# Attention's shift written into the score bank by ScalarE in 22 of 32 steps, in place of a product of ones

### What is the reference?

```python
def _L0_conv_ref(x, Wq, bq, Wk, bk):
    ...
    xf = x.reshape(n, c, L)                       # L = 4096, c = 128
    q = jnp.einsum('dc,ncl->ndl', Wq, xf) + bq[None, :, None]
    k = jnp.einsum('dc,ncl->ndl', Wk, xf) + bk[None, :, None]
    v = k
    scores = jnp.einsum('ncl,ncm->nlm', q, k) / jnp.sqrt(jnp.float32(c))
    attn = jax.nn.softmax(scores, axis=-1)
    right = jnp.einsum('nlm,ncm->nlc', attn, v)
    out = xf.transpose(0, 2, 1) + right
    return out.reshape(n, c, h, w)

# layer 3: 3x3 deformable convolution: four bilinear corners at each of nine sampled points
val = corner(y0, x0) + corner(y0, x0 + 1) + corner(y0 + 1, x0) + corner(y0 + 1, x0 + 1)
out = jnp.einsum('bckhw,ock->bohw', val * mask[:, None], weight)   # then batch norm, relu

# --- layers ---
x = x + _L0_conv_ref(_gn(x), ...)
x = x + _L1_conv_ref(_gn(x), ...)
x = x + _L2_conv_ref(_gn(x), ...)
x = x + _L3_conv_ref(_gn(x), ...)
```

### Which lines change?

In images 1 to 3, a step whose number in its chunk is 2 or more and isn't 3 modulo 4 (22 of 32) has no product of ones. ScalarE instead copies an image of the shift (128 x 512, made once for each chunk by a product of ones and a copy into the second half of `xst`) into the score bank, at the end of its step at for step at + 2, after the exponent that frees the bank and the sampling work of that step. The scores wait for that copy, and their three products accumulate onto it. The other steps and image 0 keep their form.

```diff
@@ -45,7 +45,15 @@
 X_COPY, X_ROWS, X_SUM = 10, 12, 13
 Q_NEXT, SHIFT = 18, 28
 LEAD, LEAD_FIRST = 6, 10
-SHIFT_FIRST, IMAGE = 24, 27
+SHIFT_FIRST, IMAGE_FIRST, IMAGE = 24, 27, 30
+
+
+def shifted_by_matmul(st):
+
+    return st < 2 or st % 4 == 3
+
+
+PRELOADS = NCH * sum(not shifted_by_matmul(st) for st in range(T))
 STATS_AT = {-5: (0, 1), -4: (2, 3), -3: (4, 5), -2: (6,), -1: (7,)}
 
 
...
@@ -260,6 +269,10 @@
                     return j
             return None
 
+        def preloads(n, at):
+
+            return PRELOADS * (n - 1) + sum(not shifted_by_matmul(b % T) for b in range(at + 1))
+
         def not_first(n):
             return not (isinstance(n, int) and n == 0)
 
...
@@ -518,16 +531,13 @@
                     last = nc.tensor.transpose(dst[0:2, t * 128:(t + 1) * 128], mhl[:, t, :], identb[:])
                 last.then_inc(s["sh_ps"], 1)
 
-            def image_of_shift(i):
-                pe.wait_ge(s["m_rdy"], i + 1)
+            def image_of_shift(n, i):
+                pe.wait_ge(s["m_rdy"], NCH * n + i + 1)
                 mm(AUX, ones2[:], m2[:, i % 2, :], start=True, stop=True).then_inc(s["si_ps"], 1)
 
             def input_rows(n, i):
                 pe.wait_ge(s["xst_rdy"], NCH * n + i + 1)
-                if n:
-                    pe.wait_ge(s["m_rdy"], NCH * n + i + 1)
-                else:
-                    pe.wait_ge(s["si_rdy"], i + 1)
+                pe.wait_ge(s["si_rdy"], NCH * n + i + 1)
                 for t in range(TB):
                     last = nc.tensor.transpose(AUX[:, t * 128:(t + 1) * 128], xst[:, 0, t * 128:(t + 1) * 128],
                                                ident[:])
...
@@ -539,14 +549,21 @@
                     pe.wait_ge(s["kl_rdy"], NCH * (n + 1))
                 if st == 0:
                     pe.wait_ge(s["m_rdy"], NCH * n + i + 1)
-                if at >= ST_RING:
+                by_matmul = shifted_by_matmul(st)
+                if not by_matmul:
+                    pe.wait_ge(s["pre_rdy"], preloads(n, at))
+                elif at >= ST_RING:
                     pe.wait_ge(s["exp_done"], STEPS * n + at + 1 - ST_RING)
                 tile = slice(st * 128, (st + 1) * 128)
                 bank = ST[at % ST_RING]
-                mm(bank, kh[:, tile], cols(qh, i % Q_RING), start=True, stop=False)
-                mm(bank, kh[:, tile], cols(ql, i % Q_RING), start=False, stop=False)
-                mm(bank, kl[:, tile], cols(qh, i % Q_RING), start=False, stop=False)
-                mm(bank, ones2[:], m2[:, i % 2, :], start=False, stop=True).then_inc(s["st_rdy"], 1)
+                mm(bank, kh[:, tile], cols(qh, i % Q_RING), start=by_matmul, stop=False, skip_group_check=not by_matmul)
+                mm(bank, kh[:, tile], cols(ql, i % Q_RING), start=False, stop=False,
+                   skip_group_check=not by_matmul)
+                last = mm(bank, kl[:, tile], cols(qh, i % Q_RING), start=False, stop=not by_matmul,
+                          skip_group_check=not by_matmul)
+                if by_matmul:
+                    last = mm(bank, ones2[:], m2[:, i % 2, :], start=False, stop=True)
+                last.then_inc(s["st_rdy"], 1)
 
             def first_scores(at):
 
...
@@ -622,13 +639,9 @@
                 for at in range(T, T + 2):
                     max_scores(n, at)
                 shift_rows(n, 0)
-                if dcn:
-                    scores(n, 0)
-                    scores(n, 1)
-                else:
-                    for at in range(3):
-                        first_scores(at)
-                    image_of_shift(0)
+                for at in range(2 if dcn else 3):
+                    (scores(n, at) if dcn else first_scores(at))
+                image_of_shift(n, 0)
                 lead = LEAD if dcn else LEAD_FIRST
                 for at in range(T + 2, T + lead):
                     max_scores(n, at)
...
@@ -648,8 +661,8 @@
                         q_project(n, i + 2)
                     if r == (SHIFT if dcn else SHIFT_FIRST) and i + 1 < NCH:
                         shift_rows(n, i + 1)
-                    if not dcn and r == IMAGE and i + 1 < NCH:
-                        image_of_shift(i + 1)
+                    if r == (IMAGE if dcn else IMAGE_FIRST) and i + 1 < NCH:
+                        image_of_shift(n, i + 1)
                     if dcn:
                         for part in range(3):
                             j = tile_at(at, 11 + part)
...
@@ -919,9 +932,19 @@
                     act.wait_ge(s["vt_ps"], NCH * (n + 1))
                 A(as_rows(xst[:, 0, :]), rows(i), ACT.Copy).then_inc(s["xst_rdy"], 1)
 
-            def image_copy(i):
-                act.wait_ge(s["si_ps"], i + 1)
-                A(shift_image[:, i % 2, :], AUX, ACT.Copy).then_inc(s["si_rdy"], 1)
+            def image_copy(n, i):
+                act.wait_ge(s["si_ps"], NCH * n + i + 1)
+                if n and i == 0:
+                    act.wait_ge(s["kl_rdy"], NCH * (n + 1))
+                A(block_image if n else shift_image[:, i % 2, :], AUX, ACT.Copy).then_inc(s["si_rdy"], 1)
+
+            def preload(n, at):
+
+                if at < STEPS and not shifted_by_matmul(at % T):
+                    act.wait_ge(s["exp_done"], STEPS * n + at + 1 - ST_RING)
+                    if at % T == 2:
+                        act.wait_ge(s["si_rdy"], NCH * n + at // T + 1)
+                    A(ST[at % ST_RING], block_image, ACT.Copy).then_inc(s["pre_rdy"], 1)
 
             def exponent(n, at):
                 if n:
...
@@ -992,10 +1015,14 @@
                 q_evacuate(n, 1)
                 shift_copy(n, 0)
                 if not dcn:
-                    image_copy(0)
+                    image_copy(n, 0)
                 for at in range(STEPS):
                     i, r = at // T, at % T
                     exponent(n, at)
+                    if dcn and at == 0:
+                        image_copy(n, 0)
+                    if dcn and r == IMAGE + 1 and i + 1 < NCH:
+                        image_copy(n, i + 1)
                     if r == 2 and i:
                         values_evacuate(n, i - 1)
                     if r == X_COPY:
...
@@ -1004,8 +1031,8 @@
                         q_evacuate(n, i + 2)
                     if r == (SHIFT + 2 if dcn else SHIFT_FIRST + 1) and i + 1 < NCH:
                         shift_copy(n, i + 1)
-                    if not dcn and r == IMAGE + 1 and i + 1 < NCH:
-                        image_copy(i + 1)
+                    if not dcn and r == IMAGE_FIRST + 1 and i + 1 < NCH:
+                        image_copy(n, i + 1)
                     if dcn:
                         for part in range(3):
                             j = tile_at(at, 13 + part)
...
@@ -1017,6 +1044,7 @@
                             j = tile_at(at, 4 + part)
                             if j is not None:
                                 second_corner(n - 1, j, part)
+                        preload(n, at + 2)
                         j = tile_at(at, 18)
                         if j is not None:
                             dcn_result(n - 1, j)
```

More of the change, by code:

```diff
@@ L173, in build @@
         shift_image = slots[:, 10:12, :]
+        block_image = xst[:, 1, :]
         FULL = C - C // NCH
@@ L281, in build @@
             "k_ps k_rdy kh_rdy kl_rdy vt_ps vt_rdy c0_rdy ql_rdy xh_zero xh_rdy xl_rdy offw_rdy "
-            "q_ps q_rdy mx_ps mx_red mh_rdy sh_ps m_rdy si_ps si_rdy sh_add "
+            "q_ps q_rdy mx_ps mx_red mh_rdy sh_ps m_rdy si_ps si_rdy sh_add pre_rdy "
             "st_rdy exp_done pl_v pl_p pv_done xst_rdy xft_ps xs_done xres_in o_evac ob_done r_out r_in "
```

### What does the profiler show before the change?

How to read it: one execution, slowest core, us unless ns; L and a number is a source line. 1 busy time by engine, 2 the same in 40 slices (tenths; PEclk the granted TensorE clock), 3 DMA queues, 4 the chain that set the end, 5 groups by cost and what they waited for, 6 DMA issues and landing times.

```text
span 4003.3 us, 81548 instructions
## 1 busy us (share of the span) xinstructions
PE 3510.7 (88%) x30003; PEld 2206.6 (55%) x30003; DVE 3277.9 (82%) x6755; ACT 1950.6 (49%) x4385; POOL 2432.9 (61%) x2656
## 2 busy tenths in 40 slices
PE   4999988989999998989999998989999998893455
PEld 1666633447777753337777763345777673343444
DVE  5999877679999967769999968859999987855666
ACT  2444423346666742346666652345666663232333
POOL 3455552458887743438888844438887855236775
PEclk9999999999999999989999999999999999995656
DMA  1000102155555412065555521045554530237775
GB/s 51 9 12 12 28 18 52 65 158 149 152 156 147 142 39 51 1 177 153 151 149 156 150 71 39 14 132 151 156 154 144 154 100 21 48 85 206 222 217 175
DMA packets 219946, 427.01 MB, mean 107 GB/s; under 512 B 27825, under 2 KB 126540, under 8 KB 217512
## 3 DMA queue, kind: packets, MB, share of 16 engines
q0 software_dynamic: 92160, 302.06, 26.2%
q1 hardware_dynamic: 127346, 119.80, 10.4%
q10 hardware_dynamic: 54, 0.01, 0.0%
HBM read 340.97 MB, written 60.71 MB: 100 GB/s over the span
## 4 chain that ended last, share of the span: by engine, by line
DVE 30%; PE 29%; POOL 8%; issue 7%; DVEq 3%; ACT 2%; SPq 2%; POOLq 0%; DMA 0%; ACTq 0%
DVE val L1302 9%; DVE mxc L1265 6%; DVE xl L1325 5%; PE bank L723 4%; PE bank L580 4%; POOL G L1765 3%; DVE val L1312 3%; PE bank L446 2%; PE bank L603 2%; DVE G L1456 2%; POOL reg L1765 2%; PE bank L546 1%; POOL x_cur L1765 1%; PE bank L549 1%; PE bank L548 1%
## 5 line engine op out<-in xcount | busy, mean ns | idle before, releaser
L1776 POOL TENSOR_TENSOR xl<-pt 128x192 bf16<-128x192 f32 (+1 forms) x1024 | 688.0, 673 | 419.1 <-ACT pt L933 204.7
L933 ACT ACTIVATE pt<-bank 128x512 f32<-128x512 f32 x1024 | 608.2, 594 | 577.5 <-PE bank L549 344.9
L1765 POOL DMA_INDIRECT G<-patch_table,idx x576 | 591.0, 1026 | 164.6 <-issue 114.5
L580 PEld LDWEIGHTS bank<-vt,pt 128*128 128x128 bf16 x8192 | 548.9, 98 | 242.5 <-ACT pt L933 3.9
L1265 DVE TENSOR_REDUCE mxc<-bank 128x1 f32<-128x512 f32 x896 | 608.0, 680 | 32.5 <-PE bank L507 30.6
L580 PE MATMUL bank<-vt,pt 128*128 128x129 bf16 (+1 forms) x8192 | 633.2, 220 | 1.1 <-ACT osb L941 1.1
L1325 DVE TENSOR_TENSOR xl<-pt 128x320 bf16<-128x320 f32 (+1 forms) x1024 | 506.9, 495 | 64.7 <-PE bank L580 47.6
L580 PE MATMUL bank<-vt,xl 128*128 128x129 bf16 x4096 | 401.3, 221 | 13.7 <-DVE xl L1325 13.4
L507 PE MATMUL bank<-reg,qh 128*128 128x512 bf16 x896 | 342.9, 384 | 12.7 <-DVE mxc L1265 9.0
L1501 DVE SCALAR_TENSOR_TENSOR G<-xn,vec,G 128x512 f32<-128x512 f32 x384 | 305.1, 832 | 24.8 <-issue 20.4
L1302 DVE SCALAR_TENSOR_TENSOR val<-G,w,val 128x128 f32<-128x128 f32 x864 | 320.3, 422 | 5.1 <-issue 0.9
(11 more groups left out here) (293 smaller groups left out, 7167.8 us busy)
## 6 DMA issues: line engine op xcount, KB each, us to landing
patch_table<-valt SPq DMA_DIRECT2D x64, 512.0 KB, 7.2
G<-patch_table,idx POOLq DMA_INDIRECT x576
x_cur<-in_x SPq DMA_DIRECT2D x4, 2048.0 KB, 8.9
xl<-in_x SPq DMA_DIRECT2D x32, 256.0 KB
attn_out<-ob SPq DMA_DIRECT2D x32, 256.0 KB, 2.6
x_store<-x_cur SPq DMA_DIRECT2D x4, 2048.0 KB, 6.5
xr<-x_store SPq DMA_DIRECT2D x32, 256.0 KB, 5.0
out<-fo SPq DMA_DIRECT2D x32, 256.0 KB
```

What stands on the lines that cost most here:

```text
L580: last = mm(O[t // 2][:, c0:c0 + width], image[:, at % ring, t * 128:(t + 1) * 128], vhl[:, values, st, 0:width], start=(st == 0 and part ...
L933: A(pt[:, at % PT_RING, :], ST[at % ST_RING] if n else ST_FIRST[at % 3], ACT.Exp, scale=SCALE).then_inc(s["exp_done"], 1)
L1765: g.indirect_dma_start(out=patches(j, k), out_offset=None, in_=table[:], in_offset=bass.IndirectOffsetOnAxis(ap=idx[:, j * K1 + k:j * K1 + ...
L1776: g.tensor_tensor(pl[:, at % PL_RING, 0:stop], pt[:, at % PT_RING, 0:stop], ph[:, at % PT_RING, 0:stop], ALU.subtract).then_inc(s["pl_p"], 1)
```

### How long did it take before?

| | |
|---|---|
| median of 3 runs | 4008.55 us (4006.12 to 4013.09) |
| span of the profiled execution | 4003.3 us |
| TensorE busy | 3510.7 us (88%) |
| VectorE busy | 3277.9 us (82%) |
| GpSimd busy | 2432.9 us (61%) |
| ScalarE busy | 1950.6 us (49%) |
| chain that ended last | VectorE 30%, TensorE 29%, GpSimd 8%, issue 7% |

### What happened to the run time?

New time over old: 0.9975, so close to no change.

The changed kernel takes 3999.15 us (median of 10 runs, 3994.36 to 4003.65) against 4008.53 us (10 runs): 9.4 us less, a ratio of 0.9975 with a 95% interval of 0.9967 to 0.9984. A second comparison, made with the last experiment, gave 4003.08 against 4006.33 us, ratio 0.9990 (0.9979 to 1.0000). The two give 9 and 3 us; all 22 runs of the changed kernel against all 66 of the kernel before have medians of 4002.1 and 4007.3 us. The profiled run is one of the longer ones: its span is 4001.9 us against 4003.3 us, and so it can't show the 9 us as a whole.

A forecast was written before the change was run, and what follows sets the result against it. The prediction took TensorE and VectorE to limit each other where attention runs beside sampling, VectorE slightly more. A gain of 25 us less 10 us for ScalarE's copies made 15 us less, 3994 us, range 3965 to 4025.

The forecast's parts named there:

- The gain of 25 us: Attention beside sampling: TensorE loses 116 us of products while VectorE keeps all its work, so only 25 us are gained.
- bounds of 8 and 56 us: Attention beside sampling: VectorE's waits for TensorE, 8 us over all, and its idle time, 56 us, enclose the gain.
- 1,790 us for three stretches: Attention beside sampling in three images: 256 steps each at 2.33 us a step, about 1,790 us.
- The charge of 10 us for ScalarE's copies: ScalarE's in-order queue: copies delay the next exponent in crowded steps, but ScalarE has slack, so 10 us are lost.
- the 86% that were forecast: ScalarE in attention beside sampling: 528 added copies, 312 us in all, raise its busy share from 68% to about 86%.
- the window of the prediction: A 200 us stretch of attention beside sampling, with TensorE busy 193.7, VectorE 193.8 and ScalarE 136.7 us.
- The 24 products and copies for the images of the shift: Small added products and copies that make the images of the shift, said to have cover elsewhere and charged nothing.
- The sum, 15 us: Whole kernel: 25 us of gain less 10 us for ScalarE's copies, so 15 us less, 3994 us.
- The way to the other side: ScalarE stays behind after crowded steps: half a microsecond in 96 tiles, 48 us lost, 4032 us; slower given 0.25.

The follow-up runs named there:

- the last experiment: Copies and missing product only in the last chunk of images 1 to 3, without unused images of the shift, against the kernel before: 4003.49 against 4006.33 us.

### Why was the prediction nearly right, and which term was mis-sized?

The main cause of the outcome: the change frees TensorE of 116 us (an estimate: 528 products at 0.22 us), but in seven of the eight query chunks VectorE is as full as TensorE (97% each) and makes up most of the chain of work that ended last, so most of the relief is hidden; it shows in the last chunk of each image, where no maxima are taken, VectorE is 71% busy and the chain is TensorE's alone. There the chunk falls from 58.0 to 53.9 us, 12.6 us over three images. In the other chunks ScalarE's copies take back what the relief gives, or more: over three images these take 1537.4 us before, 1527.6 us with the product left out and no copy, 1559.3 us with the copies and the product kept, and 1545.6 and 1539.0 us in two traces of the changed kernel. With the change in the last chunk alone the kernel took 4003.5 us, with the full change beside it 4003.1 us, against 4006.3 us before; with the change in the first seven chunks alone it took 4012.4 against 4008.4 us.

- **The gain of 25 us, since VectorE keeps all its work whatever TensorE is freed of.** Right in size. With the product left out and no copy in its place the kernel took 3983.6 us, 24.8 us less than before. That VectorE held the steps was shown from the other side too: halving its maxima gave 53 us while TensorE kept all its work. The 25 us were a choice between bounds of 8 and 56 us, so that they came out to the us is luck. The place was missed: the prediction spread the gain over all steps, from a window inside the first chunks, and counted 1,790 us for three stretches that take 1,712 us. Its upper bound of 56 us, VectorE's idle time, was too small for the same reason: in image 1 alone VectorE idled 32 us, 16.6 of them in the last chunk. Of the relief without copies, 17.4 us came from the last chunks and 9.8 us from the other seven.
- **The charge of 10 us for ScalarE's copies.** This is the term that was mis-sized. With the copies made and the product of ones kept as well the kernel took 4028.0 us, 19.6 us more than the 4008.4 us before; and the changed kernel gains 15 us less than the one with the product left out and no copy (9.4 against 24.8 us), 22 us less by the second comparison (3.3 us). The copy itself took what was taken for it (594 ns, 314 us in all), and ScalarE got less busy than the 86% that were forecast: 80% in the window of the prediction, and from 69% to 81% in the first seven chunks of image 1. The mechanism that was named, a copy that delays the next exponent and the scores that wait for it, is seen in the trace and was priced too low. From 860 to 3320 us GpSimd's low parts waited 123.5 us for exponents (40.5 us before), and TensorE's products waited 21.7 us and its weight loads 54.6 us for copies, which didn't exist before. That this place in ScalarE's order is what costs the 20 us is read from these waits: no run put the copy elsewhere. Over three images the copies made the first seven chunks 22 us longer where the product was kept, and the last chunk no longer (172.9 against 174.4 us); where the product was gone they made the last chunk 4.7 us longer (161.7 against 157.0 us).
- **The 24 products and copies for the images of the shift, put at nothing.** Open. They are part of the 19.6 us. The change in the last chunk alone took 4007.6 us (4008.4 before) with all 24 and 4003.5 us (4006.3 before) with the three that it uses, which the noise doesn't tell apart.
- **The sum, 15 us.** 24.8 us of relief less 19.6 us for the copies, each measured by itself, is 5 us; measured were 9.4 and 3.3 us. 3994 us was forecast, 3999 and 4003 us measured.
- **The way to the other side: ScalarE stays behind after its crowded steps, 48 us lost, 4032 us in all.** The copies cost 20 us instead of 48 us, and didn't outweigh the relief.

That one brake is behind another showed when VectorE was relieved by halved maxima: the change was then worth 15.5 us (3951.2 to 3935.6 us), and the product left out without copies 31 us (3920.1 us), far from 116 us. So VectorE's maxima alone don't account for what is hidden. GpSimd idles only 1.4 us in 200 before its low parts there, against 19.3 us in the kernel before, and in chunks 0 to 6 of image 1 TensorE waits 15.8 us for it; that it is the bound there is read from the waits.

The Trainium skill, Perfetto Trace Analysis, "Identifying the Most-Contended Engine", takes the engine with the highest occupancy as the one to improve, and has TensorE's headroom judged by its weight loads or its rate of arithmetic, since its matmul busy share is no good measure. The trace agrees: in chunks 0 to 6 of image 1 TensorE's products and VectorE are both busy 97%, TensorE's weight loads 71% (361.9 of 511.7 us), and it was VectorE that paid: taking half of its maxima from it gave 53 us, taking 116 us from TensorE gave 25 us.

The Trainium skill, ScalarE: Activation LUTs, "Step-by-step: what each stage is for", says that ScalarE reaches PSUM faster than SBUF as a destination. The trace of the changed kernel agrees for data that come from SBUF. Three copies of 128 x 512 on ScalarE, 1150 to 1350 us, the numbers being busy us and mean ns:

```profile
L947 ACT ACTIVATE bank<-xst 128x512 f32<-128x512 f32 x57 | 33.9, 595 | 0.0
...
L933 ACT ACTIVATE xst<-xn 128x512 f32<-128x512 f32 x3 | 1.9, 634 | 0.0
...
L939 ACT ACTIVATE xst<-bank 128x512 f32<-128x512 f32 x3 | 1.8, 597 | 7.4 <-PE bank L536 7.4
```

From SBUF into a bank it took 595 ns, from SBUF to SBUF 634 ns (this one reads rows of a padded image), and from a bank into SBUF 597 ns.

What stays open: the size of the change between 3 and 9 us, as the two comparisons differ by more than either interval is wide to one side; and why the last chunk alone, with all images of the shift made, came out at 4007.6 us (1 us less than before) and the first seven alone 4 us slower, which doesn't add up to a gain. In the traces the first seven chunks of three images took 1545.5 us with all images of the shift and 1540.9 us without the unused ones, but a single trace moves by as much.

### What carries over to other kernels?

Where two engines are 97% busy, the relief of one is hidden by the other, stage by stage: look for the stage in which the other has less to do (here the last chunk, without maxima) and make the change there. Here that took 22 steps of an image in place of 176 for the same time within the noise. Work that moves to an engine with free time still has a price by its place in that engine's order; here 314 us of copies on an engine that was 69% busy cost some 20 us. A window for such a sum should not be taken from the middle of a stretch alone.

### What did the runs show of the hardware?

- VectorE's maximum over 512 columns of a bank took 679 ns, over 256 columns 414 ns.
- GpSimd's low part (128 x 192) took 614 ns on average in the kernel before and 708 ns with VectorE's maxima halved, at the same shape; VectorE's share of that split (128 x 320) went from 546 to 552 ns, and to 586 ns with the product left out as well. What lengthens them is open.
- The layers after the attention, untouched by any run, took 361.0 and 359.0 us in one trace at a granted clock of 0.95 and 0.96 on average, and 364.0 and 362.0 us at 0.94 and 0.95 in another:

```profile
1442.00:1806.00 364.00, 319.02 (x2351) 136.58 (x2349) 256.30 (x376) 123.58 (x187) 148.58 (x129) 0.94 0.24 67
2373.00:2735.00 362.00, 317.99 (x2352) 137.62 (x2353) 256.25 (x376) 123.72 (x187) 148.61 (x129) 0.95 0.24 68
```

- A product issued to accumulate onto what ScalarE wrote into the bank costs what one that overwrites costs: the first product of a step took 383 ns on average with 22 of 32 onto a copy, and 381 ns before.
